# Attention with a routed feed-forward gate: the hand-kept orders of steps replaced, and zeroing moved from VectorE to GpSimd

## Chip, cores and metric

One core of one Trainium2 chip. The metric is the device time of one execution in microseconds (us), from three runs of the kernel before. Engines are named as in the profile: PE is TensorE (PEld its weight loads), DVE VectorE, ACT ScalarE, POOL GpSimd, SP SyncE, which only issues transfers here. SPq is SP's issue queue.

## What is computed

Four batches of 1024 tokens with 128 features. Cut to what matters:

```python
xn = layernorm(x)
q, k, v = split(xn @ w_qkv + b_qkv)        # 16 heads of 8
# heads 0-3: causal over all keys; heads 4-15: causal, window of 32
s = softmax(q k^T / sqrt(8), masked) v @ w_out + b_out
scores = sigmoid(xn @ gate_w.T)            # 16 experts, 4 groups
cw = top 4 of the best 2 groups, normalised, times 2.5
y = sum_e cw_e * Wd_e (silu(Wg_e xn) * (Wu_e xn)) + shared expert
out = x + s * silu(xn + y)
```

## The kernel before

The whole program is five sections in a row: FIRST (constants, weights, and the head of batch 0), BODY three times, LAST. A section is one list of steps. Each engine walks the same list (`walk`) and does its own part of every step, so one list sets the order on all five engines. Between the engines stand semaphores; the eight PSUM banks have a pair each (filled, emptied). Banks 0 to 2 go round for attention steps, 3 to 5 for `xT`, `q`, `k`, `gate`, `weights` and the experts' `up`.

A list is woven from streams (`woven`): a string of letters says from which stream the next step is taken; within a stream the order is fixed. FIRST_ORDER (lines 154), BODY_ORDER (155 to 158) and LAST_ORDER (159 to 161) are these strings. The letters: I constants and weight tiles, P the preparation of a batch, T the routing, V the values, X the experts, A the operands of attention, R the scores and their products with V, C the normalised context, 0 and 1 the two halves of the output.

Steps that are spoken of below, with their lines:

- P: `stats`, `ln` (layer norm on DVE, with one power on POOL, L1223); `xT` (PE transposes L614, ACT evacuates L915, DVE casts L1090, POOL takes the low part L1228); `gate` (PE L646, ACT tanh L926); `q`, `k` (PE L572 to L574, ACT two copies L923 and L924, POOL the low part L1235), after whose second halves SP writes the planes in DRAM (L517); `strips`, `pads`, `kpads` (SP alone: L526, L536, L546, they read the planes back as block-diagonal operands `qpad` and `kpad`); `max` 0.0 to 0.3 (PE L684 and L690, DVE L1178), `maxdone` (POOL L1245).
- I: `fill` (DVE zeroes one half of `kpad`, L1105; the second one also writes a plane of constants, L1108 to L1113, after which SP writes it to DRAM, L500), `setup` (seven ACT operations on constants, L819 to L826, and DVE L958 and L960), `small` (PE L603 and L604, DVE L1154 to L1156), `weights` (nine steps w0.0 to w2.8: PE transposes L596, ACT L840 or L842, DVE `up_lo` for the first six), `vbias`, `ones`.
- T: `route` 0 to 6 (DVE alone, a chain of small operations, from `sc` to `cw`), `cwT` (PE L654, ACT, DVE).
- X: `up` c.t (PE: a row of weights L779 and two products of three matmuls each; ACT L854, L859, L865; POOL L1253), `times` (DVE L1140, POOL L1262), `down` (PE L791).
- A and R in a batch: `qfull` g.c (PE L662 and L663, ACT L929) starts the operands of head group g; `strips`, `pads`, `kpads` of the next group follow on SP; `max` g.n, then `score` g.n (PE, ACT exp L936) and `pv` g.n (PE).

SP goes through its transfers in the order of the list. For group 1 it waits for `qfull` 0.0 to be evacuated (L524), for later groups for steps of the groups before. At the start of a batch PE has `qfull` 0.0 as its first step, and `max` 3.0, the first of the 48 of group 3, as the one that needs the last group of transfers. `qpad` and the first half of `kpad` are zeroed by DVE ahead of everything, `qpad` in `credits` (L953).

Of the kernel before, what the change touches and what calls it, by code (L numbers as in the profile page):

```python
# [16 lines left out]
F32 = mybir.dt.float32  # L17
# [124 lines left out]
def expert_steps(c):  # L142
    out = []
    for t in range(NUP + LAG_DOWN):
# [4 lines left out]
        if t >= LAG_DOWN:  # L149
# [1 line left out]
    return out  # L151


FIRST_ORDER = ("IPIPIPPIPIITTPIIPTTTPPVITTPIVIITTIXXXXIVPPPVPPVXXVPXXIXPVPPVXPXXVVXXX")
BODY_ORDER = ("AAXRRAXXAXPARRAXAXRAXAAAAARPRRAXAAAAAAAXAAXRRAARARAARRRRARAAAAAAAAAAAAARAXARAXRRXRPAXRAXAAAARRRA"
              "AARAAAARAXRRARRARRAAAARXARRRRXARAPAARRXRARRRRXRAAPRAXAAXRARXRRRRRARRARRAAPPARXAXRRRPXRRCRRRXXRRR"
              "RRPRTRRPRXRRRRXRRXRTRRRRPXRRTPTXRRXRTXRRRRXXXRRRPRRRRCTRXRRRRRRRRRRRRPTRPXXRXPPPXRRRTRRRPTRXCXVX"
              "CV00XVXVV1X1VXVPV0XXVXV1XXXXX")
LAST_ORDER = ("AXAXARRRXAXARXXRAAAAAAAXAAARAARRRAARXARAARAAAARRRAAXARRAAAAAAAAAAXAAAXAAARXRRRARAXRAAARARRAAAAAA"
              "RXXARARARXRARARARRRAARARAAARARAXAAXAAXARARXAXAARRARRRRRRRRRXRRRRRRXRAAXRRXRXRXRRRXRRRRRCRRRRRXRX"  # L160
              "RCRRRRRXRRRRRRRRRRRRRRRRRRXRXRRRRRXRRRRRRRRRRRRRRRRRRXXRXXCXCXX0X0X1011")


FIRST_EXPERTS = expert_steps(0) + [("z", 0), ("z2", 0)]
# [127 lines left out]
def build(nc, x, w_qkv, b_qkv, w_out, b_out, gate_w, gate_bias, Wg, Wu, Wd, Ws_g, Ws_u, Ws_d,  # L292
          c32, c16, out):
    with ExitStack() as ctx:
# [3 lines left out]
        def sem(name):  # L298
            return ctx.enter_context(nc.semaphore(name))
# [63 lines left out]
        qpad = sb("qpad", [P, NBLK, 4, BLK], F16)  # L363
        qall = sb("qall", [P, 2, S], F16)
        kall = sb("kall", [P, 2, S], F16)
        kpad = sb("kpad", [P, 2, NBLK, 4, BLK], F16)
# [37 lines left out]
        k32_loaded = sem("k32_loaded")  # L404
# [22 lines left out]
        qpad_loaded = [sem(f"qpad{half}_loaded") for half in range(2)]  # L427
        kpad_loaded = [sem(f"kpad{i}_loaded") for i in range(2)]
        plane_ready = sem("plane_ready")
        planes_written = sem("planes_written")  # L430
        strips_loaded = [sem(f"strips{i}_loaded") for i in range(2)]
        qg_ready = sem("qg_ready")
# [30 lines left out]
        def sections(eng, walk):  # L463

            walk(At(FIRST, 0))
            for b in range(B - 1):
                walk(At(BODY, b))
            walk(At(LAST, B - 1))
# [13 lines left out]
        def _(sp):  # L482
# [12 lines left out]
                return v[b] if isinstance(b, int) else v[bass.ds(b, 1)].rearrange("a p t d -> p (a t) d")  # L495

            sp.wait_ge(plane_ready, 1)
            for u in range(2):
                for w, plane in enumerate((kpad[:, 1].rearrange("p j h q -> p (j h q)")[:, 0:S], maxd[:].rearrange("p j q -> p (j q)"))):
                    sp.dma_start(planes[2 * u + w, :, PARTS - 1, :, :], plane).then_inc(planes_written, 16)  # L500
# [60 lines left out]
        def _(pe):  # L561
# [25 lines left out]
            def walk(at):  # L587
                b, opened = at.b, set()
                for s in at.steps:
                    kind = s[0]  # L590
# [5 lines left out]
                            ins = pe.transpose(ps[:, P * (i - s[2]):P * (i - s[2] + 1)], stage[:, s[1], i, :], ident)  # L596
                        done(at, s, ins)
                    elif kind == "small":
                        pe.wait_ge(k32_loaded, 16)
                        pe.wait_ge(small_loaded, 5 * 16)  # L600
                        pe.wait_ge(small_ready, 1)
                        ps = fill(at, s)
# [62 lines left out]
                    elif kind == "max":  # L665
# [9 lines left out]
                        if g == GLOBAL:  # L675
                            j, c, cols = GM[n]
# [6 lines left out]
                        else:  # L683
                            pe.matmul(ps[:], constbf("identb"), constbf("win0" if n == 0 else "win"), start=True, stop=False,  # L684
                                      skip_group_check=True)
                            for i in range(LOC):
                                j = LOC * n + i
# [6 lines left out]
                    elif kind == "score":  # L694
# [10 lines left out]
                        if g == GLOBAL:  # L705
                            j, h, c, q0, cols = GT[n]
# [17 lines left out]
                    elif kind == "pv":  # L724
# [7 lines left out]
                        if g == GLOBAL:  # L732
# [4 lines left out]
                            for m in range(n - GHEADS + 1, n + 1):  # L737
                                j, h, c, q0, cols = GT[m]
# [54 lines left out]
                    elif kind == "outT":  # L793
# [4 lines left out]
                            ins = pe.transpose(ps[:, P * i:P * (i + 1)], sT[:, CH * c + P * i:CH * c + P * (i + 1)], ident)  # L798
                        done(at, s, ins)

            sections(pe, walk)


# [141 lines left out]
        def _(dve):  # L945
            def credits():

                for r in emptied:
                    dve.sem_inc(r, 1)
                for st in stored:  # L950
                    dve.sem_inc(st, 16)
                dve.memset(ones_row[:], 1.0).then_inc(small_ready, 1)
                dve.memset(qpad[:], 0.0)  # L953

            def setup():

# [100 lines left out]
            def walk(at):  # L1057
# [3 lines left out]
                for s in at.steps:  # L1061
                    kind = s[0]
# [39 lines left out]
                                                  qall[r, GLOBAL % 2, chunk(c)].rearrange("p (j q) -> p j q", q=BLK))  # L1102
                        ins.then_inc(qg_ready, 1)
                    elif kind == "fill":
                        dve.memset(kpad[:, s[1]], 0.0)  # L1105
                        if s[1] == 1:
                            dve.wait_ge(k32_loaded, 16)
                            dve.tensor_reduce(wsum[:, 0:1], ident.rearrange("p (a d) -> p a d", d=HD)[:, :, 0], AX_X, ALU.add)  # L1108
                            dve.drain()
                            dve.tensor_scalar(maxd[:].rearrange("p j q -> p (j q)"), qpad[:].rearrange("p j h q -> p (j h q)")[:, 0:S],  # L1110
                                              wsum[:, 0:1], None, ALU.add).then_inc(plane_ready, 1)
                            dve.wait_ge(fills_ready, 1)
                            dve.tensor_copy(cwT[:], ctxT[:])  # L1113
# [6 lines left out]
                    elif kind == "ctx":  # L1120
                        c, q = s[1], CH * s[1] + QTR * s[2]
# [69 lines left out]
        def _(pool):  # L1191
            def walk(at):
                b = at.b
                if at.section is FIRST:
                    pool.memset(half[:], -0.5)
                    pool.memset(pre[:], 0.0)
                    pool.memset(ctxT[:], 0.0).then_inc(fills_ready, 1)
                    pool.memset(causal[:], 0.0)
                    pool.memset(vg[:], 0.0)
                    pool.drain()  # L1200
                    pool.memset(vg[:, :, :, HD:2 * HD], 1.0).then_inc(fills_ready, 1)
                    pool.drain()
# [142 lines left out]
```

## Time and profile before

| | us |
|---|---|
| median of three runs | 529.96 |
| lowest, highest | 528.85, 534.11 |
| the profiled execution's own time | 530.82 |
| its span, first to last instruction | 529.0 |
| PE busy in the span | 480.5 |
| DVE, ACT, POOL busy | 340.3, 330.3, 265.9 |

Mean granted clock of PE: 0.981. Matmuls are pipelined, so the busy time of PE overlaps itself; the start of one to the start of the next is what one costs. The execution's own time is 1.82 us over its span, and 0.86 us over the median of the runs.

### The profile page before, as it was taken

The numbers are of one execution on the slowest core, as the hardware profiler recorded it, in microseconds if no ns is written. First come the engines' busy times: TensorE is split into PE (matmuls) and PEld (weight loads), VectorE is DVE, ScalarE is ACT, GpSimd is POOL, SyncE is SP. The second block draws the span as 40 slices with busy tenths as digits, with TensorE's granted clock in tenths as the row PEclk, the third lists the DMA queues.
The fourth block names the chain that finished last, engine by engine and source line by source line (L and its number), as shares of the span: only waits on it lengthen the run. The fifth ranks groups of instructions, "written<-read, shape, count | busy, mean of one in ns | idle before, by whom it ended". The sixth has DMA issues, their size and how long they took to land.

```text
span 529.0 us, 10545 instructions
## 1 busy us (share of the span) xinstructions
PE 480.5 (91%) x3804; PEld 289.0 (55%) x3832; DVE 340.3 (64%) x755; ACT 330.3 (62%) x654; POOL 265.9 (50%) x239
## 2 busy tenths in 40 slices
PE   1969988999999988999999998999999987989995
PEld 0756655555457655555446765555456755544442
DVE  6876464885687555777588474877588532686415
ACT  3456744767957544666957546566967556266972
POOL 3227851265736952155745972155744962016623
PEclk9979998999999999999999999999999999899999
DMA  9256383000350575000360396000260187000001
GB/s 216 80 164 115 58 103 64 1 1 2 124 76 0 165 96 82 1 1 1 93 109 0 91 162 89 2 0 1 82 119 2 48 156 97 2 2 0 1 1 40
DMA packets 144077, 32.37 MB, mean 61 GB/s; under 512 B 120966, under 2 KB 136346, under 8 KB 144026
## 3 DMA queue, kind: packets, MB, share of 16 engines
q1 hardware_dynamic: 143696, 31.41, 30.2%
q8 instruction: 30, 0.49, 0.4%
q10 hardware_dynamic: 330, 0.30, 0.3%
q14 instruction: 21, 0.17, 0.1%
HBM read 22.25 MB, written 9.44 MB: 60 GB/s over the span
## 4 chain that ended last, share of the span: by engine, by line
PE 72%; DVE 9%; ACT 6%; issue 6%; SPq 2%; POOL 2%; DMA 1%; POOLq 1%; DVEq 0%; ACTq 0%
PE bank L791 10%; PE bank L739 7%; PE bank L678 6%; PE bank L572 6%; PE bank L574 6%; PE bank L573 6%; PE bank L708 5%; DVE mxp L1176 4%; PE bank L755 4%; PE bank L779 3%; ACT stage L936 2%; PE bank L690 2%; PE bank L720 2%; PE bank L646 2%; PE bank L662 1%
## 5 line engine op out<-in xcount | busy, mean ns | idle before, releaser
L936 ACT ACTIVATE stage<-bank 128x512 f32<-128x512 f32 (+3 forms) x240 | 112.5, 528 | 62.0 <-PE bank L720 32.2
L1253 POOL TENSOR_TENSOR wrow<-wrow,gates 128x512 f32<-128x512 f32 x64 | 82.1, 1283 | 97.1 <-ACT wrow L865 96.9
L1176 DVE TENSOR_REDUCE mxp<-bank 128x1 f32<-128x512 f32 (+4 forms) x192 | 90.3, 518 | 41.1 <-PE bank L681 32.8
L1262 POOL TENSOR_TENSOR hid<-hid,wrow 128x512 f32<-128x512 f32 x64 | 81.8, 1278 | 37.1 <-DVE hid L1140 31.9
L1140 DVE SCALAR_TENSOR_TENSOR hid<-hid,bank 128x512 f32<-128x512 f32 x72 | 48.7, 680 | 60.0 <-PE bank L574 39.9
L791 PE MATMUL bank<-hid,down_w 128*128 128x512 f32 x144 | 77.8, 629 | 0.0
L854 ACT ACTIVATE hid<-bank 128x512 f32<-128x512 f32 x72 | 43.3, 602 | 51.1 <-PE bank L574 50.9
L1245 POOL TENSOR_TENSOR maxd<-mxp,k 128x512 f16<-128x512 f32 x32 | 33.4, 1048 | 79.7 <-DVE mxp L1176 45.7
L678 PE MATMUL bank<-kall,qpad 128*128 128x512 f16 (+4 forms) x192 | 54.0, 331 | 12.6 <-issue 6.8
L572 PE MATMUL bank<-xh,up_hi 128*128 128x512 f32 x144 | 58.3, 405 | 0.0
L708 PE MATMUL bank<-kpad,kall 128*128 128x512 f16 (+3 forms) x192 | 55.3, 330 | 2.0 <-ACT stage L936 0.6
L574 PE MATMUL bank<-xl,up_hi 128*128 128x512 f32 x144 | 56.7, 394 | 0.0
L573 PE MATMUL bank<-xh,up_lo 128*128 128x512 f32 x144 | 56.5, 392 | 0.0
L1178 DVE TENSOR_REDUCE mxp<-bank 128x8 f32<-128x512 f32 x48 | 31.8, 687 | 23.8 <-PE bank L690 23.4
L708 PEld LDWEIGHTS bank<-kpad,kall 128*128 128x128 f16 x192 | 18.0, 97 | 51.7 <-issue 24.1
L859 ACT ACTIVATE gates<-bank 128x512 f32<-128x512 f32 x72 | 43.2, 600 | 1.6 <-POOL wrow L1253 1.3
L739 PE MATMUL bank<-stage,vg 128*32 128x512 f32 (+3 forms) x384 | 40.5, 498 | 0.0
L678 PEld LDWEIGHTS bank<-kall,qpad 128*128 128x128 f16 x192 | 17.2, 98 | 42.7 <-DVE mxp L1176 23.5
L865 ACT ACTIVATE wrow<-bank 128x512 f32<-128x512 f32 x64 | 39.1, 610 | 0.0
L779 PE MATMUL bank<-cwT,pairsel 128*128 128x512 f32 x64 | 33.7, 526 | 0.8 <-ACT wrow L865 0.7
L572 PEld LDWEIGHTS bank<-xh,up_hi 128*128 128x128 f32 x144 | 27.3, 189 | 9.6 <-issue 3.8
L1123 DVE RECIPROCAL denT<-denT 128x256 f32<-128x256 f32 x16 | 27.8, 1745 | 5.1 <-ACT ctxT L893 5.1
(158 smaller groups left out, 884.4 us busy)
## 6 DMA issues: line engine op xcount, KB each, us to landing
planes<-qkh SPq DMA_DIRECT2D x16, 256.0 KB, 3.1
qtmp<-planes SPq DMA_DIRECT2D x16, 256.0 KB, 3.2
kall<-planes SPq DMA_DIRECT2D x16, 256.0 KB, 3.5
qpad<-planes SPq DMA_DIRECT2D x128, 32.0 KB, 2.9
kpad<-planes SPq DMA_DIRECT2D x48, 64.0 KB, 3.3
xin<-in_L_attn_x_dram SPq DMA_DIRECT2D x4, 512.0 KB, 4.6
planes<-qkl SPq DMA_DIRECT2D x8, 256.0 KB, 3.0
xres<-in_L_attn_x_dram SPq DMA_DIRECT2D x4, 512.0 KB, 4.1
```

Of the source, the lines that this page charges most:

```text
L572: pe.matmul(ps[:], w_hi, x_hi, start=True, stop=False)
L573: pe.matmul(ps[:], w_lo, x_hi, start=False, stop=False)
L574: return pe.matmul(ps[:], w_hi, x_lo, start=False, stop=True)
L678: ins = pe.matmul(ps[:, 0:cols], qpad[:, j, :, :], kall[:, g % 2, CH * c:CH * c + cols], start=True, stop=not last, skip_group_check=True)
L708: ins = pe.matmul(ps[:, 0:cols], kall[:, g % 2, P * j:P * (j + 1)], kpad[:, g % 2, q0 // BLK:(q0 + cols) // BLK, h, :], start=True, stop=n ...
L739: ins = pe.matmul(acc[BLK * h:BLK * (h + 1), q0 - CH * c:q0 - CH * c + cols], vg[:, j, h, :], prob[:, (SCORES_BEFORE[g] + m) % NPROB, 0:cols],
L779: done(at, s + (x,), pe.matmul(ps[:], pairsel[:, t, :], cwT[:, chunk(c)], start=True, stop=True))
L791: pe.matmul(banks[Y][:], down_w[:, t, :], hid[:, i % NHID, :], start=(t == 0), stop=(t == NUP - 1)).then_inc(down_done, 1)
L936: act.activation(prob[:, t % NPROB, 0:cols], ps[:, 0:cols], ACT.Exp).then_inc(freed, 1)
L1176: ins = dve.tensor_reduce(mxp[:, c, j:j + 1], ps[:, 0:cols], AX_X, ALU.max)
L1253: pool.tensor_tensor(row, row, gates[:], ALU.mult).then_inc(gated, 1)
L1262: pool.tensor_tensor(hid[:, i % NHID, :], hid[:, i % NHID, :], wrow[:, (EP * c + t) % NWT, :] if t < EP else gates[:], ALU.mult)\
```

## The change

All three strings are replaced by others of the same letters (the streams are the same, so within a stream nothing moves). The zeroing of `qpad` and of both halves of `kpad` goes from DVE to POOL, as 32-bit words; DVE's `fill` 1 waits for the first of these and SP's first plane write for all three (semaphore `pads_zeroed`). PE waits for the constants `k32` once at its start, not in `small`.

```diff
-FIRST_ORDER = ("IPIPIPPIPIITTPIIPTTTPPVITTPIVIITTIXXXXIVPPPVPPVXXVPXXIXPVPPVXPXXVVXXX")
...
+FIRST_ORDER = ("PPIPPIPIIPPTITIPITTIIIITTIVPTPVTTPXXVVVXXVIXIVPXPXIXXPVPPPPPVPXVXXXXX")
...
+        pads_zeroed = sem("pads_zeroed")
...
             sp.wait_ge(plane_ready, 1)
+            sp.wait_ge(pads_zeroed, 3)
...
                     elif kind == "small":
-                        pe.wait_ge(k32_loaded, 16)
                         pe.wait_ge(small_loaded, 5 * 16)
...
+            pe.wait_ge(k32_loaded, 16)
             sections(pe, walk)
...
                 dve.memset(ones_row[:], 1.0).then_inc(small_ready, 1)
-                dve.memset(qpad[:], 0.0)
...
                     elif kind == "fill":
-                        dve.memset(kpad[:, s[1]], 0.0)
                         if s[1] == 1:
+                            dve.wait_ge(pads_zeroed, 1)
                             dve.wait_ge(k32_loaded, 16)
...
                 if at.section is FIRST:
+                    pool.memset(qpad[:].rearrange("p j h q -> p (j h q)").bitcast(F32), 0.0).then_inc(pads_zeroed, 1)
                     pool.memset(half[:], -0.5)
...
+                    if kind == "fill":
+                        pool.memset(kpad[:, s[1]].rearrange("p j h q -> p (j h q)").bitcast(F32), 0.0).then_inc(pads_zeroed, 1)
+                        continue
```

What this moves, at three places. First ACT at the start of the program: `kbf`, `repeat` and `pairsel` are `setup`, `xT` the evacuations of the two transposed halves, `th` that of `gate`. Before:

```order
L819 ACT_TABLE_LOAD
L819 ACTIVATE kbf<-k 128x128
L822 ACTIVATE kbf<-k 128x448
L823 ACTIVATE kbf<-k 128x64
L822 ACTIVATE kbf<-k 128x448
L823 ACTIVATE kbf<-k 128x64
L824 ACTIVATE repeat<-k 128x512
L826 ACTIVATE pairsel<-k 128x1024
L915 ACTIVATE xT<-bank 128x512 x2
```

After:

```order
L917 ACT_TABLE_LOAD
L917 ACTIVATE xT<-bank 128x512
L821 ACTIVATE kbf<-k 128x128
L824 ACTIVATE kbf<-k 128x448
L825 ACTIVATE kbf<-k 128x64
L824 ACTIVATE kbf<-k 128x448
L825 ACTIVATE kbf<-k 128x64
L826 ACTIVATE repeat<-k 128x512
L828 ACTIVATE pairsel<-k 128x1024
L917 ACTIVATE xT<-bank 128x512
L928 ACTIVATE th<-bank 128x128
```

The seven operations of `setup` now stand between the two evacuations. Next PE at the start, from the third `q` or `k` product on: `stage` is a weight tile, `wqk_hi` and `wqk_lo` belong to `q` and `k`, `wv` to the values, `cw` to the routing's result. Before:

```order
L630 MATMUL bank<-wv,xT 128x128 x4
L596 MATMUL bank<-k,stage 128x128 x4
L572 MATMUL bank<-xh,wqk_hi 128x512
L573 MATMUL bank<-xh,wqk_lo 128x512
L574 MATMUL bank<-xl,wqk_hi 128x512
L596 MATMUL bank<-k,stage 128x128
L639 MATMUL bank<-vn_hi,repeat 128x384
L640 MATMUL bank<-vn_lo,repeat 128x384
L596 MATMUL bank<-k,stage 128x128 x8
L654 MATMUL bank<-k,cw 16x128 x8
```

After:

```order
L598 MATMUL bank<-k,stage 128x128 x18
L631 MATMUL bank<-wv,xT 128x128 x4
L574 MATMUL bank<-xh,wqk_hi 128x512
L575 MATMUL bank<-xh,wqk_lo 128x512
L576 MATMUL bank<-xl,wqk_hi 128x512
L574 MATMUL bank<-xh,wqk_hi 128x512
L575 MATMUL bank<-xh,wqk_lo 128x512
L576 MATMUL bank<-xl,wqk_hi 128x512
L640 MATMUL bank<-vn_hi,repeat 128x384
L641 MATMUL bank<-vn_lo,repeat 128x384
L655 MATMUL bank<-k,cw 16x128 x8
```

The second half of `q` and of `k`, from which SP's plane writes come, now stands behind 18 weight transposes in a row, among them w2.0 and w2.4. Third PE in the first BODY, from `max` 2.0 (L684 and L690) towards `max` 3.0: L715 and L720 are a `score`, L791 is `down`, L662 and L663 are `qfull`. Before:

```order
L690 MATMUL bank<-kall,qpad 128x64 x8
L791 MATMUL bank<-hid,down_w 128x512
L715 MATMUL bank<-kbf 128x512
L720 MATMUL bank<-qall,kpad 128x64 x8
L684 MATMUL bank<-kbf 128x512
L690 MATMUL bank<-kall,qpad 128x64 x8
L684 MATMUL bank<-kbf 128x512
L690 MATMUL bank<-kall,qpad 128x64 x8
L715 MATMUL bank<-kbf 128x512
L720 MATMUL bank<-qall,kpad 128x64 x8
```

After:

```order
L691 MATMUL bank<-kall,qpad 128x64 x8
L792 MATMUL bank<-hid,down_w 128x512
L716 MATMUL bank<-kbf 128x512
L721 MATMUL bank<-qall,kpad 128x64 x8
L716 MATMUL bank<-kbf 128x512
L721 MATMUL bank<-qall,kpad 128x64 x8
L716 MATMUL bank<-kbf 128x512
L721 MATMUL bank<-qall,kpad 128x64 x8
L716 MATMUL bank<-kbf 128x512
L721 MATMUL bank<-qall,kpad 128x64 x7
```

The four scores of group 1 now all stand ahead of `max` 2.2 and 2.3. The steps that stand between `qfull` 0.0 and `max` 3.0 are the same ones in both kernels, in every batch; only their order differs. SP's list of transfers, 103 rows, is the same but for the line numbers.

## Rows read from the trace of the kernel before

**Rows 1.** Stage, length; PE, PEld, DVE, ACT, POOL busy; clock; DMA share, GB/s.

```profile
0.00:57.70 57.70, 39.25 (x190) 31.12 (x193) 40.83 (x116) 28.47 (x51) 25.61 (x36) 0.94 0.55 132
57.70:85.10 27.40, 23.50 (x321) 15.98 (x324) 13.16 (x37) 16.64 (x31) 17.04 (x15) 1.00 0.69 105
85.10:180.20 95.10, 93.33 (x626) 53.95 (x630) 70.44 (x148) 64.19 (x131) 50.56 (x43) 0.98 0.17 37
302.40:327.50 25.10, 22.86 (x319) 15.73 (x321) 12.91 (x36) 14.98 (x28) 14.85 (x13) 1.00 0.84 148
```

**Rows 2.** Timeline of SP and PE in the first batch: first and last transfers, then max 3.0.

```profile
59.66 0.34 SPq L526 DMA_DIRECT2D qtmp<-planes  x1
...
79.35 5.98 SPq L536 DMA_DIRECT2D qpad<-planes  x8
...
85.11 0.18 PE L678 MATMUL bank<-kall,qpad 128*128 128x32 f16 x1 [1.40 <-issue]
```

**Rows 3.** Timeline 0 to 16 us (start, duration, engine, line, operation, idle before).

```profile
0.73 0.43 SPq L483 DMA_DIRECT2D xin<-in_L_attn_x_dram  x1
...
1.23 0.95 POOL L1197 MEMSET ctxT<- 128x1024 f32 x1
...
4.50 0.31 ACT L819 ACTIVATE kbf<-k 128x128 bf16<-128x128 f32 x1
...
6.12 1.57 DVE L1066 BATCH_NORM_STATS2 top<-xin 128x6 f32<-128x128 f32 x8
...
6.46 1.04 ACT L826 ACTIVATE pairsel<-k 128x1024 fp32r<-128x1024 f32 x1
...
12.55 2.37 PE L614 MATMUL bank<-k,xin 128*128 128x128 f32 x8 [3.65 <-DVE xin L967]
...
14.96 0.60 ACT L915 ACTIVATE xT<-bank 128x512 f32<-128x512 f32 x1 [0.66 <-PE bank L614]
```

**Rows 4.** The tile xin, its transfers in the first 60 us.

```profile
DMA to landing us min/median/max: 4.7/4.9/5.0
```

**Rows 5.** Timeline 16 to 40 us: gate, routing, the second halves, transfers, experts.

```profile
16.42 3.43 PE L646 MATMUL bank<-turned,xT 128*128 128x16 f32 x16
...
18.35 1.28 DVE L964 TENSOR_TENSOR up_lo<-bank,up_hi 128x512 fp32r<-128x512 f32 x2
...
20.20 0.23 DVE L967 TENSOR_SCALAR sc<-th 128x128 f32<-128x128 f32 x1 [0.57 <-ACT th L926]
...
26.46 2.44 POOL L1235 TENSOR_TENSOR qkl<-sT,qkh 128x512 f16<-128x512 f32 x2 [1.64 <-ACT qkh L924]
26.48 1.28 DVE L964 TENSOR_TENSOR msk<-msk,gm 128x128 f32<-128x128 f32 x1
...
29.32 0.69 ACT L923 ACTIVATE sT<-bank,turned 128x512 f32<-128x512 f32 x1
...
33.53 0.69 PE L639 MATMUL bank<-vn_hi,repeat 128*128 128x384 f32 x1 [4.13 <-DVE vn_lo L964]
...
35.79 0.29 DVE L1053 SCALAR_TENSOR_TENSOR cw<-msk,wsum 128x128 f32<-128x128 f32 x1
...
36.97 4.54 SPq L536 DMA_DIRECT2D qpad<-planes  x8
...
39.64 0.40 PE L779 MATMUL bank<-cwT,pairsel 128*128 128x512 f32 x1
```

**Rows 6.** Transfers by line, the row of qpad (last number: us to landing).

```profile
qpad<-planes SPq DMA_DIRECT2D x128, 32.0 KB, 2.9
```

**Rows 7.** Timeline of PE: max 0.2, and qfull 0.0 at the end of FIRST.

```profile
50.72 0.38 PE L684 MATMUL bank<-kbf 128*128 128x512 bf16 x1
...
57.72 0.38 PE L662 MATMUL bank<-qtmp,k 128*128 128x512 f16 x1
```

**Rows 8.** Busy time in a stretch after a wait of PE (columns as in rows 1).

```profile
31.60:38.30 6.70, 4.77 (x20) 3.77 (x21) 4.86 (x15) 2.03 (x4) 0.22 (x1) 0.50 0.69 217
```

**Rows 9.** Line L967 of DVE: one operation over the four batches (ns min/median/max).

```profile
L967 DVE TENSOR_SCALAR gm<-cnt x8: 168/178/920, 25.8 to 384.8; 128x32 f32<-128x32 f32 x8
```

More of the change, by code:

```diff
@@ L151, in expert_steps @@
     return out
-FIRST_ORDER = ("IPIPIPPIPIITTPIIPTTTPPVITTPIVIITTIXXXXIVPPPVPPVXXVPXXIXPVPPVXPXXVVXXX")
[L155 to L161, printed above, removed]
+FIRST_ORDER = ("PPIPPIPIIPPTITIPITTIIIITTIVPTPVTTPXXVVVXXVIXIVPXPXIXXPVPPPPPVPXVXXXXX")
+BODY_ORDER = ("AAAXRRRXAPRXXXAAAAAAAXRXAAARARPRAAXAAAAARXAXRRRRRAAAAARRRAAAAAAAARAAAAAAXAAAXRRRRXAPRAXXAAAARRRA"
+              "AAAARAAXRRARARARRRARAAAXXRARRRARRAPRAAXARRRRRXRRAAPAXAAXRRRRRXAAARRRRRRAAXRAPPAXRRPRXRRRXRXRTRRR"
+              "RRPRRTPRRRRRXRRTXRRRXXRPRRRRXRXRRRRRPPTRCTRXTXRRRRXRXCRRPRXTPRRRRPPRRRRRRRRXRXXPRRRRRXRTTRPCXXVX"
+              "V0XVC0VXVXVXV1V1VXXP0X1VXXXXX")
+LAST_ORDER = ("AAXXARRRRRAXAXXAARRXAARAAAARAXAXAAARRARAARRXAAAARARRAAAAAAAAAAAAAAXAAAXARAXRRRAAXARARRARARRAAAAA"
+              "RXAXARAARARARARRRRAARRAAAARXAAXARAXARXARAXAAAXAARRRRRRRXRRRXRRRRRRRRAAXRXRXRRXRRRRXXRRRRRRRRRRRX"
+              "RCRRRXRRRRRRCRRRRXRRRRRRRRXRRRRRRXRRXRRRRRRRRRRRRRRRRRXRXXX0XCCX0X1X011")
 FIRST_EXPERTS = expert_steps(0) + [("z", 0), ("z2", 0)]
```

## The prediction

> **What bounds the kernel now.** I read busy time first: PE is busy 480.5 of 529.0 us and no other engine over 65%, so only PE's 48.5 us without work can be won, and the question is where they lie. Busy time by stage answers it [rows 1]. From the start to `qfull` 0.0 of batch 0 PE is busy 39.3 of 57.7 us: 18.4 us lost. In each batch a first stage, from `qfull` 0.0 to `max` 3.0, costs 2 to 5 us (27.40 - 23.50 = 3.9, 25.10 - 22.86 = 2.2). The rest of a batch is all but full: 93.33 of 95.10.
>
> The first stage has a bound of its own. The timeline shows SP issuing without a pause from 59.66 until 79.35 + 5.98 = 85.33, and `max` 3.0 starting at 85.11, after a wait [rows 2]; SP is bound by its own issues, 38 of them in 25.7 us, 0.68 each. PE waits at the end of this stage, so an order can only move the wait, unless it puts more work of PE into the stage.
>
> In the head the timeline shows the chain: the tokens land, DVE normalises them, PE transposes, ACT evacuates [rows 3], `gate`, then DVE's routing from `sc` to `cw`, during which PE waits 4.13 us for DVE; beside it the second halves of `q` and `k`, whose planes SP writes and reads back as `qpad` [rows 5]. PE then runs from the experts' first weight row at 39.64 [rows 5] to `qfull` 0.0 at 57.72 [rows 7].
>
> **The change part by part, head.** (1) DVE loses three memsets. `xin` is issued at 0.73 [rows 3] and lands 4.7 later [rows 4], at 5.43; statistics began at 6.12 [rows 3], when DVE's second memset was over. Now 5.45: -0.65, and PE can transpose at 11.9 instead of 12.55. POOL gains three memsets of 2048 words. Its 1024 words take 0.95 [rows 3], so 2048 about 1.8. The first delays POOL's start from 0.7 to 2.5 and its other fills to 5.5; its power is wanted at about 8: hidden. The second follows right behind POOL's power and lies beside DVE's last small operations before `xin`. Another small operation of DVE, `gm`, takes 0.178 mostly and 0.920 at its longest [rows 9], and `msk` took 1.28 beside POOL's `qkl` [rows 5]: DVE can be held until POOL is done. The memset would hold it for at most what is left of 1.8 when DVE gets there, 1.4. No row shows this for a memset; I take 0 and keep 1.4 for the range. The third follows POOL's work on the second `xT`, ahead of the low part of `q`, which is wanted at about 24: hidden.
>
> The Trainium skill (SBUF — State Buffer, Who interferes with whom) speaks against this part: a VectorE instruction in a two-port mode contends with any GpSimd instruction, one with two SBUF inputs only with a GpSimd instruction that reads SBUF, and who starts first holds the ports. By that rule the small `tensor_scalar` before `xin` would wait for the memset and the sum would be 1.4 higher. The trace agrees as far as it goes (`msk` at 1.28), and no run so far shows a memset doing it.
>
> (2) ACT. `setup` took from 4.50 to 6.46 + 1.04 = 7.50, 3.0 us in which ACT had nothing else to do [rows 3]. Now it stands between the two evacuations of `xT`. The first half is transposed 2.37 / 2 = 1.2 us after 11.9, its evacuation (0.60) ends at 13.7, `setup` at 16.7, the second evacuation at 17.3; before it ended at 14.96 + 0.60 = 15.56 [rows 3]. `gate` waits for it, and for `small`, whose copies DVE now makes behind its cast of that half (0.8 in all): 18.1 instead of 16.42. So `sc` starts at 21.9 instead of 20.20 [rows 5]: +1.7.
>
> (3) DVE between `sc` and `cw`. `up_lo` of weight tiles are woven in: before one of 128 columns and two of 512, now two and four. A pair of 512 takes 1.28 [rows 5], so two more and a small one (0.28 by size and overhead, an estimate) cost +1.56. The first of them must wait: its tile is behind `q` on PE, and its copy on ACT behind the two copies of `q`, which come to 24.7 by the durations above, when DVE is there at 23.5; with a smaller wait at w0.8: +1.45. Against this, `msk` took 1.28 beside POOL's `qkl` [rows 5], some 1.0 over its size. POOL has no `qkl` there now: -1.0, and -0.8, an estimate from the same row, for the operations beside the next `qkl`. `cw` is ready at 36.08 + 1.7 + 1.56 + 1.45 - 1.8 = 39.0: **+2.9**.
>
> (4) PE and the second halves. PE comes to w2.0 after w1.8; its bank is w1.0's, which DVE empties only behind routing part 3, by the shifts above at 33.0. So PE waits again some 3.5 us, instead of the 4.13 before [rows 5]. Then eight transposes (1.7), the values' product (1.7), and the second halves of `q` and `k`, six matmuls. After the wait before, the granted clock was 0.50 in 31.6 to 38.3 [rows 8], the lower level (1.2 GHz); I take it for this stretch too: 2.6. ACT starts on the last `k` at 39.3 instead of 29.32 [rows 5]: **+10.0**. Everything that SP does from there shifts by as much, so `qpad` is issued from 47.0 instead of 36.97 [rows 5]; its second half's last transfer is issued 4.0 later and lands after 2.9 [rows 6], with up to 0.6 more in this stretch: 53.9 to 54.5. `max` 0.2 waits for it. Before, this load had 6 us to spare and `max` 0.2 ran at 50.72 [rows 7].
>
> (5) The end of FIRST is the later of two. By the loads: from `max` 0.2 to `qfull` 0.0 took 57.72 - 50.72 = 7.0 [rows 7]; one value step (0.4) is now ahead of it, 6.6 stay; 54.2 + 6.6 = 60.8. By the experts: their first weight row 2.9 later, 42.5, and then 18.1 as before: 60.6. So `qfull` 0.0 comes at 60.8: **+3.1**. From below, `q` and `k` at full clock (-1.2) and 1 us out of the experts' 18.1 give +1.5; from above, the memset's 1.4 and a stretch at half speed give +6.
>
> **Batches.** The steps of PE between `qfull` 0.0 and `max` 3.0 are the same in both kernels, SP's list is the same, and SP's releases (`qfull` 0.0, `max` 1.1, `score` 0.3, `qfull` 1.1, `max` 2.3) still come before SP wants them: `max` 2.3 moves behind three scores of some 0.45, to about 80, and SP gets to it at 82. So 0 for the stage. After it PE is 98% busy; the weaving of `max` 3, `score` 3 and the experts changes in many places and by nothing I can sign. Its bounds: at best the 1.8 us of each such stage (-6 in all with the last), at worst as much (+6); I take 0. The last steps of the output go as before (`proj` 0 earlier, but what ends last is the second half): 0.
>
> **Sum.** 530.8 (the profiled execution) + 3.1 = 533.9; that execution lies 0.86 over the median of the runs, so for the median 529.96 + 3.1 = **533.1**. A measurement of this kernel tells about 1% (5.3 us) from no change.
>
> **Rivals.** *The longer waits take the clock (slower).* Place: PE at `max` 0.2, before `qfull` 0.0. If `qpad` lands at 54.5 or later PE waits over 2 us, and the next stretch runs at 0.50 [rows 8] as that after the 4.13 us did; 6.6 us of work at half speed for half its length is +3.3. [...] For it: the loads shift by 10 us and had 6 to spare. Against: PE may still be busy with experts until 54. 529.96 + 3.1 + 3.3 = 536.4, and 537.8 where the memset holds DVE too.
>
> *Nothing moves (same).* The head's +3.1 is covered: the experts after `cwT` are packed closer and the routing needs no longer. For it: rows of PE between 39.6 and 57.7 have small waits. Against: three causes in a row delay `cw`. 530.
>
> *The new weave wins in the batches (faster).* The stage after `max` 3.0 gives back 1.5 in each of four, and the wait of the first stage is not SP's alone, so that a third of its some 15 us goes: 529.96 + 3.1 - 6 - 5 = 522. For it: after `max` 3.0 PE still lacks 1.8 us and runs at 0.98 of the clock [rows 1]. Against: SP issues without a pause [rows 2], which no order mends.
>
> **How the numbers follow.** Forecast 0.45, its own range 531 to 536; clock rival 0.25; nothing 0.17; faster 0.13. Faster by over 1%: 0.11 of the last. Slower by over 1% (535.3): 0.09 of the forecast and 0.24 of the clock rival, 0.33. Within 1%: 0.56. The range takes in most of both sides: 526.0 to 538.5.
>
> **What would show it.** In the profile after: statistics at 5.45; the second evacuation of `xT` at 16.7 behind `pairsel`; `gate` at 18.1; `cw` at 39.0; `qpad` issued from 47; `max` 0.2 at 54 after a wait for `qpad`; `qfull` 0.0 at 60.8; from there to `max` 3.0 again 25 to 27.5 us with PE waiting at its end, and 94 to 96 to the next `qfull` 0.0. The forecast is wrong if `cw` comes before 37, or if a stage of a batch is over 1 us shorter or longer than in [rows 1].

## The result, and the profile after

The changed kernel takes 537.18 us (median of 4 runs, 536.35 to 538.38) beside 529.89 for the kernel before: a ratio of 1.0136, interval 1.0096 to 1.0176. On another chip it took 536.27 beside 530.25: 1.0102, interval 1.0062 to 1.0141. So it is slower, by 1.0 to 1.4%. The forecast was 533.1, with 531 to 536 as its own range; 537.2 lies above that, and inside the stated 526.0 to 538.5 only because that range was widened for the rivals.

The profiled execution took 537.52 with a span of 535.7. Busy time by stage of the kernel after (columns: stretch, length; PE, PEld, DVE, ACT, POOL busy; clock; DMA share, GB/s):

```profile
0.00:62.86 62.86, 38.82 (x191) 30.37 (x193) 38.45 (x113) 28.51 (x53) 33.01 (x41) 1.00 0.50 121
62.86:88.95 26.09, 22.83 (x322) 15.88 (x325) 12.66 (x37) 14.77 (x28) 15.05 (x13) 1.00 0.73 111
88.95:183.52 94.57, 92.58 (x624) 53.72 (x628) 71.71 (x148) 64.41 (x133) 50.49 (x43) 0.98 0.17 37
307.48:334.69 27.21, 24.60 (x321) 16.55 (x324) 12.38 (x37) 13.92 (x27) 15.30 (x13) 0.94 0.79 138
```

Against [rows 1], the head is 5.2 us longer (62.86 for 57.70) with the same work of PE in it (38.82 for 39.25): PE lacks work for 24.0 us instead of 18.4. The long stage behind it has kept its length, 94.6 for 95.1. The two short ones shown are 26.1 and 27.2 for 27.4 and 25.1: each differs by more than the 1 us that the prediction allowed, but one down and one up. From `qfull` 0.0 to the end of the span it is 472.8 us for 471.3. So 5.2 of the 6.7 us that the span has grown by lie in front of `qfull` 0.0. The head of the kernel after, in its timeline (start, duration, engine, line, operation, idle time before it and what ended it):

```profile
0.72 1.80 POOL L1196 MEMSET qpad<- 128x2048 f32 x1 [0.29 <-POOLq L1338]
...
5.65 1.64 DVE L1067 BATCH_NORM_STATS2 top<-xin 128x6 f32<-128x128 f32 x8 [3.75 <-DMA xin<-in_L_attn_x_dram]
...
8.34 1.64 POOL L1228 TENSOR_TENSOR y<-ve,half 128x8 f32<-128x8 f32 x1 [2.95 <-DVE ve L968]
9.93 1.80 POOL L1208 MEMSET kpad<- 128x2048 f32 x1
...
10.50 1.26 DVE L968 TENSOR_SCALAR nw<-nw 128x8 f32<-128x8 f32 x1
11.83 0.17 DVE L965 TENSOR_TENSOR rstd<-y,nw 128x8 f32<-128x8 f32 x1
...
16.87 1.04 ACT L828 ACTIVATE pairsel<-k 128x1024 fp32r<-128x1024 f32 x1
17.82 0.57 ACT L917 ACTIVATE xT<-bank 128x512 f32<-128x512 f32 x1
...
19.34 3.57 PE L647 MATMUL bank<-turned,xT 128*128 128x16 f32 x16 [3.31 <-DVE gb L1157]
...
23.25 0.23 DVE L968 TENSOR_SCALAR sc<-th 128x128 f32<-128x128 f32 x1 [0.44 <-ACT th L928]
...
39.73 0.29 DVE L1054 SCALAR_TENSOR_TENSOR cw<-msk,wsum 128x128 f32<-128x128 f32 x1
```

The statistics begin when the tokens land, the first gain. At 9.93 POOL starts the memset of `kpad`'s first half; a DVE operation on eight numbers a partition, whose neighbours take 0.17, then takes 1.26 and ends with the memset at 11.7. In the kernel before it took 0.17 as well:

```profile
10.89 0.17 DVE L967 TENSOR_SCALAR nw<-nw 128x8 f32<-128x8 f32 x1
```

The second evacuation of `xT` waits until ACT has made its tables (`pairsel` is the last). `gate`, 16.42 before [rows 5], is at 19.34, `sc` at 23.25 for 20.20, and `cw` is ready at 40.02 for 36.08.

Transfers and the end of FIRST in the kernel after:

```profile
39.10 0.69 ACT L925 ACTIVATE sT<-bank,bq 128x512 f32<-128x512 f32 x1 [0.61 <-PE bank L576]
...
40.26 0.69 ACT L925 ACTIVATE sT<-bank,turned 128x512 f32<-128x512 f32 x1
40.45 2.32 POOL L1240 TENSOR_TENSOR qkl<-sT,qkh 128x512 f16<-128x512 f32 x2 [10.54 <-ACT qkh L926]
...
43.45 0.47 PE L780 MATMUL bank<-cwT,pairsel 128*128 128x512 f32 x1 [0.90 <-DVE cwT L965]
...
44.77 0.88 SPq L519 DMA_DIRECT2D planes<-qkl  x1
...
49.18 0.34 SPq L528 DMA_DIRECT2D qtmp<-planes  x1
...
50.04 4.40 SPq L538 DMA_DIRECT2D qpad<-planes  x8
...
54.66 0.39 PE L691 MATMUL bank<-kall,qpad 128*128 128x32 f16 x8 [1.43 <-DMA qpad<-planes]
...
56.17 0.39 PE L685 MATMUL bank<-kbf 128*128 128x512 bf16 x1 [0.22 <-DMA qpad<-planes]
...
62.86 0.38 PE L663 MATMUL bank<-qtmp,k 128*128 128x512 f16 x1
```

The experts' first weight row is 3.8 later than before (39.64, [rows 5]), and in front of `max` 0.0 stands a wait of 1.43 for `qpad` that was not there. From the weight row to `qfull` 0.0 it takes 19.41 instead of 57.72 - 39.64 = 18.08.

### The profile page after: what moved, and what is told of

It reads as the page before. It is cut to its first block, busy times and chain, and to the rows that moved or that the text cites. A ratio compares the mean times of both kernels' runs of the same rounds, so it can differ in the third digit from the quotient of the medians.

```text
span 535.7 us, 10544 instructions
## 1 busy us (share of the span) xinstructions
PE 479.3 (89%) x3805; PEld 289.4 (54%) x3832; DVE 342.9 (64%) x752; ACT 328.4 (61%) x654; POOL 272.9 (51%) x242
## 4 chain that ended last, share of the span: by engine, by line
PE 66%; DVE 9%; ACT 6%; issue 6%; SPq 6%; DMA 5%; DVEq 1%; POOL 1%; POOLq 0%; ACTq 0%
PE bank L792 9%; PE bank L574 6%; PE bank L740 6%; PE bank L679 6%; PE bank L576 5%; PE bank L575 5%; PE bank L709 5%; PE bank L756 4%; DVE mxp L1177 3%; ACT stage L938 3%; SPq L538 3%; DMA kall<-planes 3%; PE bank L780 3%; PE bank L721 2%; SPq L548 2%
## 5 line engine op out<-in xcount | busy, mean ns | idle before, releaser
L792 PE MATMUL bank<-hid,down_w 128*128 128x512 f32 x144 | 79.6, 639 | 0.0
L740 PE MATMUL bank<-stage,vg 128*32 128x512 f32 (+3 forms) x384 | 39.4, 496 | 0.0
L1240 POOL TENSOR_TENSOR qkl<-sT,qkh 128x512 f16<-128x512 f32 x16 | 18.9, 1179 | 35.0 <-ACT qkh L926 35.0
L931 ACT ACTIVATE qall<-bank 128x512 f16<-128x512 f32 x32 | 18.1, 596 | 23.2 <-PE bank L664 23.2
```

The lines of the kernel that those rows point to most:

```text
L740: ins = pe.matmul(acc[BLK * h:BLK * (h + 1), q0 - CH * c:q0 - CH * c + cols], vg[:, j, h, :], prob[:, (SCORES_BEFORE[g] + m) % NPROB, 0:cols],
L792: pe.matmul(banks[Y][:], down_w[:, t, :], hid[:, i % NHID, :], start=(t == 0), stop=(t == NUP - 1)).then_inc(down_done, 1)
```

## The experiments

In all of them "head" is the start of `qfull` 0.0 in the profiled execution. Kernels with the same FIRST and the same zeroing differ in it: 62.86, 63.35 and 62.76 (after, e13, e2), 57.72 and 56.88 (before, e3), 56.78 and 58.24 (e1, e12). So a head alone says nothing below some 1 us. `gate` repeats within 0.3 in each of these groups; `sc` within 0.2 in the first, and it moved by 0.65 and 0.47 in the two others. The expected times below were written on the scale of the first chip; on the chips of the runs the kernel before took 532.25 (e1, e2, e3, e6), 530.81 (e4, e5, e8, e9) and 530.25 (e12, e13, e15), so they are to be read as ratios. The milestones, read from each timeline (us; `cw` is its end):

| kernel | gate | sc | cw | weight row | qpad issued | head | ratio, interval |
|---|---|---|---|---|---|---|---|
| before | 16.42 | 20.20 | 36.08 | 39.64 | 36.97 | 57.72 | 1 |
| POOL zeroes, old orders (e1) | 15.85 | 19.71 | 35.65 | 38.65 | 36.41 | 56.78 | 1.0004, 0.9977 to 1.0032 |
| new batches only (e3) | 16.43 | 19.55 | 35.15 | 38.81 | 36.56 | 56.88 | 0.998, 0.9945 to 1.0015 |
| all but FIRST (e12) | 16.12 | 20.18 | 36.07 | 40.17 | 37.72 | 58.24 | 1.0022, 0.9998 to 1.0046 |
| orders only, DVE zeroes (e15) | 18.23 | 22.15 | 39.44 | 42.20 | 48.23 | 61.05 | 1.0046, 1.0018 to 1.0074 |
| new FIRST, POOL zeroes (e2) | 19.25 | 23.16 | 39.93 | 43.07 | 49.72 | 62.76 | 1.0087, 1.0057 to 1.0117 |
| after | 19.34 | 23.25 | 40.02 | 43.45 | 50.04 | 62.86 | 1.0136, 1.0096 to 1.0176 |
| after, again (e13) | 19.42 | 23.34 | 40.60 | 43.95 | 50.61 | 63.35 | 1.0102, 1.0062 to 1.0141 |
| tables early (e4) | 18.00 | 21.91 | 38.68 | 41.52 | 48.15 | 61.10 | 1.0075, 1.0050 to 1.0100 |
| kpad zeroed early (e5) | 18.47 | 22.38 | 39.16 | 42.60 | 49.32 | 62.26 | 1.0059, 1.0028 to 1.0089 |
| both early (e6) | 16.71 | 20.62 | 37.90 | 40.67 | 46.97 | 59.99 | 1.0059, 1.0028 to 1.0090 |
| q and k early (e8) | 19.39 | 23.30 | 41.50 | 44.90 | 41.34 | 63.57 | 1.0114, 1.0074 to 1.0154 |
| all three early (e9) | 16.72 | 20.63 | 38.57 | 43.03 | 38.47 | 61.63 | 1.0066, 1.0040 to 1.0092 |

**Which part of the change costs?** Three kernels take one part each.

```diff
 e1: the code of after, and of the kernel before:
+FIRST_ORDER = ("IPIPIPPIPIITTPIIPTTTPPVITTPIVIITTIXXXXIVPPPVPPVXXVPXXIXPVPPVXPXXVVXXX")
 (with its BODY_ORDER and LAST_ORDER)
 e2: the code of after, with BODY_ORDER and LAST_ORDER of before
 e3: the code of before, with BODY_ORDER and LAST_ORDER of after
```

> The zeroing on POOL with the three old order strings. In the old order POOL zeroes the first half of kpad ahead of its power, so nothing should hold DVE there; the statistics start 0.5 us earlier, and DVE loses 1.8 us between the transposed halves. Head theory (the new FIRST order costs the time): qfull 0.0 within 1 us of the 57.72 us of before, the time 529 to 530.5. Rival (the move of the zeroing costs the time, through POOL holding DVE up): qfull 0.0 at 59 or later, the time 531.5 or more.

> The zeroing on POOL and the new FIRST order, with the old BODY and LAST orders. Head theory: qfull 0.0 at 62.9 us as in the changed kernel, and most of the loss is there: 533.5 to 535.5. Rival (the new orders of the batches cost the larger part): 531 to 532.5.

> The kernel before with the new BODY and LAST orders alone; zeroing on DVE, old FIRST. Head theory: within 1.5 us of before, 529 to 531.5, qfull 0.0 at 57.7. Rival (the batches): 533 or more. The faster case of the prediction would be 526 or less here.

e2 has the head of the kernel after (62.76) and is slower by 0.87%; e1 and e3 can't be told from the kernel before. So the loss comes with the new FIRST_ORDER. In e1 POOL clears the first half of `kpad` at 5.52, ahead of its power, and the small operation on `nw` takes 0.17, as expected (where the rest of the gain goes is told in the last section). It is the new order, in which two `P` stand ahead of the first `I`, that puts the memset behind the power.

**The two missing cells.** e12 is the kernel after with the old FIRST_ORDER; e15 has all new orders but lets VectorE zero, and e13 is the kernel after itself.

```diff
 e15: the code of before, with the three new orders and
+            pe.wait_ge(k32_loaded, 16)
             sections(pe, walk)
```

> The changed kernel (POOL zeroes, new BODY_ORDER and LAST_ORDER) with one part undone: the old FIRST_ORDER. Theory (the loss is the beginning, made by the new FIRST_ORDER; the batches and the zeroing are each worth nothing that adds up): qfull 0.0 at 56.7 to 57.8, stages of 26 to 28.5, median 0.3% below to 0.3% above the kernel before. Rival (the new batches cost 1 to 2 us once POOL zeroes, which is the rest of the changed kernel's 7 us): median 0.3 to 0.6% above the kernel before, with the extra time in the stages or behind them.

> The kernel before with the three new orders and TensorE's wait for the constants ahead of its list, so VectorE still zeroes qpad and kpad. Theory (the new FIRST_ORDER costs what it costs by itself, and the zeroing by POOL brings 0.5 us at the start and gives 1.1 back by holding nw): nw 0.17, statistics at about 6.1, the first half of kpad zeroed between the two halves of xin on VectorE (1.76), sc at 23 to 24, no long operation on maxd, qfull 0.0 at 62.3 to 63.5. Rival (the new FIRST_ORDER only works with VectorE free of the memsets): both memsets add to the path, sc 2 us or more later, qfull 0.0 at 64.5 or later.

> The changed kernel itself once more, on the chip of the two others, as their scale. Theory: qfull 0.0 at 62.7 to 63.0, the beginning of fixed length, median 0.9 to 1.4% above the kernel before, since the beginning alone is 5.1 us (1.0%). Rival (the batches of the changed kernel are slower by a fixed 1.5 us): ratio 1.3% or more again.

e12 is the kernel before within 0.8 us in each milestone and 0.2% in time; its head, 58.24, is 0.4 over its expected range. Behind the head it takes 471.3 us, as the kernel before, which speaks against its rival (the batches cost something once POOL zeroes), but the interval, up to 0.46%, does not exclude that. e13's head, 63.35, is over its range too (62.7 to 63.0): heads are less fixed than I took them to be. Its ratio of 1.0102 is under the 1.3% of its rival, and its interval is not.

In e15 the new order alone costs 3.3 us of head, less than its theory had it (61.05, not 62.3 to 63.5), with the statistics at 5.62 where 6.1 was expected and `sc` at 22.15 where 23 to 24 was: the memset on VectorE does no harm. VectorE there makes it between the halves of `xin`:

```profile
5.62 1.65 DVE L1067 BATCH_NORM_STATS2 top<-xin 128x6 f32<-128x128 f32 x8 [1.58 <-DMA xin<-in_L_attn_x_dram]
...
10.49 0.17 DVE L968 TENSOR_SCALAR nw<-nw 128x8 f32<-128x8 f32 x1
...
12.47 1.76 DVE L1106 MEMSET kpad<- 128x2048 uint32 x1 [0.38 <-issue]
14.15 0.93 DVE L968 TENSOR_SCALAR xin<-xin,mv,rstd 128x128 f32<-128x128 f32 x4
...
15.77 1.04 ACT L827 ACTIVATE pairsel<-k 128x1024 fp32r<-128x1024 f32 x1
16.71 0.57 ACT L916 ACTIVATE xT<-bank 128x512 f32<-128x512 f32 x1
```

The memset delays the second half of `xin`, but ACT is making its tables until 16.8 and could not evacuate that half earlier: it is hidden. And the statistics start at 5.62 here too. So under the new order the zeroing by POOL gains nothing at the start and delays everything from `xin` on by 1.1 us (gate 19.34 for 18.23). Under the old FIRST_ORDER the same edit changes nothing in the head (57.5 on average in e1 and e12, 57.3 in before and e3); under the new one it adds 1.9 (63.0 on average of three, against 61.05, which is one profile). In time e15 and e13, on the same chip, are 1.0046 and 1.0102, with intervals that just overlap.

**The terms of the head.** Two edits put ACT's tables ahead of its list, and the memset of `kpad`'s first half ahead of POOL's; e6 has both, e4 and e5 one each.

```diff
 e4, ACT:
+                if at.section is FIRST:
+                    (the code of "setup": kbf, repeat, pairsel)
...
                     if kind == "setup":
-                        (the same code)
                         continue
 e5, POOL:
+                    pool.memset(kpad[:, 0]..., 0.0).then_inc(pads_zeroed, 1)
                 for s in at.steps:
...
+                    if kind == "fill" and s[1] == 0:
+                        continue
```

> The changed kernel, but ACT does setup ahead of its list, and POOL zeroes the first half of kpad ahead of its power. Head theory: gate comes at 16.1 to 16.6 us instead of 19.34, DVE's small tensor_scalar before xin takes 0.17 instead of 1.26, and everything behind it moves up by about 3: qfull 0.0 at 59.5 to 60.5 instead of 62.9, the time 534 to 535. Rival (the place of the second halves of q and k behind the weight tiles alone sets the end of the head, whatever comes before it): qfull 0.0 stays at 62 or later, 536.5 or more.

> The changed kernel with one edit: ScalarE makes its small tables (`setup`) ahead of its list, so no longer between the two evacuations of `xT`. It still has the 1.25 us of VectorE's table operation beside POOL's memset of kpad (1.1 more than before). Theory (three terms add up: tables between the evacuations, memset beside VectorE, late q and k products; the first two together gave back 2.9 us of the 5.1 in the run with both): second evacuation of xT at 15.4 to 15.8, gate at 17.3 to 17.8, first weight row of the values 1.3 to 1.8 us earlier than in the changed kernel, first query product qfull 0.0 at 61.0 to 61.5. Rival (what was gained by both came from the memset alone, the tables lie beside a wait for the loads of x): second evacuation at 17 or later, qfull 0.0 at 62.6 to 62.9.

> The changed kernel with one edit: POOL zeroes the first half of kpad ahead of its list, before the power and y. Theory: the VectorE operation on nw takes 0.17 instead of 1.26, everything from the x8 product on is 1.1 us earlier, qfull 0.0 at 61.6 to 61.9 (62.86 in the changed kernel). Rival (the power waits for POOL, and y is as late as before by the memset moved ahead of it): x8 product within 0.3 of the changed kernel's 12.08, qfull 0.0 at 62.6 to 63.1.

Against the kernel after, e4 takes 1.34 off `gate`, `sc` and `cw` and 1.76 off the head; e5 takes 0.87, 0.87, 0.86 and 0.60 (its tokens landed 0.2 later, statistics at 5.86 for 5.65; the operation on `nw` takes 0.17 again); e6 takes 2.6 off `gate` and `sc`, 2.1 off `cw`, whose last operation there lasts 1.15 beside POOL's `qkl`, and 2.87 off the head. Both causes are shown by `gate` and `sc`, and each rival falls. The head of e4 lies in its range; e5's fell 0.4 short of its own, `gate` in e6 came 0.1 behind its range, and `gate` in e4 came at 18.00 for 17.3 to 17.8, since the next thing in line is late too: DVE's `wqk_lo` lasts 1.35 (0.42 in the kernel before) beside POOL's `xl` and holds up its cast of the second half.

```profile
14.49 0.60 ACT L918 ACTIVATE xT<-bank 128x512 f32<-128x512 f32 x1 [6.99 <-PE bank L615]
...
15.51 0.60 ACT L918 ACTIVATE xT<-bank 128x512 f32<-128x512 f32 x1 [0.41 <-PE bank L615]
15.63 1.26 POOL L1234 TENSOR_TENSOR xl<-xT,xh 128x512 fp32r<-128x512 f32 x1 [3.82 <-DVE xh L1092]
15.82 1.35 DVE L962 TENSOR_TENSOR wqk_lo<-hid,wqk_hi 128x256 fp32r<-128x256 f32 x1
17.09 0.41 DVE L1092 CAST xh<-xT 128x512 fp32r<-128x512 f32 x1
```

These are rows of e4. The second evacuation starts 1.0 behind the first instead of 3.4, ends at 16.11, and its cast waits until 17.09.

**The late second halves of `q` and `k`.** e8 moves the two `P` back behind the weight tile of eight; e9 does this on top of e6.

```diff
-FIRST_ORDER = ("PPIPPIPIIPPTITIPITTIIIITTIVPTPVTTPXX...
+FIRST_ORDER = ("PPIPPIPIIPPTITIPIPPTTIIIITTIVTVTTPXX...
```

> The changed kernel with one edit: the last q and k products stand right behind the weight tile of eight, as in the kernel before, not 10 us later. Theory (the loads of qpad that they hold back cost 1.4 to 1.6 us, the rest is the chain of gate, value weights and experts): last sT at about 31.5, qpad's loads issued at 40 to 42, no wait of TensorE for qpad at max 0.0, qfull 0.0 at 61.0 to 62.0. Rival A (the loads set the end alone): qfull 0.0 at 59 or earlier. Rival B (the work moved ahead only pushes the gate's evacuations and the experts back): qfull 0.0 at 62.5 or later.

> All three edits: tables ahead of the list, first half of kpad zeroed ahead of it, last q and k products right behind the weight tile of eight. Theory (three terms are the whole 5.1 us of the beginning): qfull 0.0 at 57.5 to 58.7, median within 0.4% of the kernel before. Rival (the order of the other steps, up tiles and value work among the power products, costs something of its own): qfull 0.0 at 59.3 or later, median 0.5% above the kernel before.

The loads come as the theory says, 8.7 us earlier, and the wait for `qpad` goes. But the head is no shorter, 63.57, so rival B holds and A falls. `cw` is 1.48 later, and the rows of e8 show where that comes from: with `q` and `k` POOL's `qkl` has moved forward too, and now lies beside the routing.

```profile
32.23 2.52 POOL L1240 TENSOR_TENSOR qkl<-sT,qkh 128x512 f16<-128x512 f32 x2 [2.27 <-ACT qkh L926]
32.77 0.77 DVE L965 TENSOR_TENSOR gt<-msk,top 128x128 f32<-128x128 f32 x1
...
33.66 1.24 DVE L965 TENSOR_TENSOR pre<-msk,top 128x128 f32<-128x128 f32 x1
```

In the kernel after, `gt` and `pre` take 0.29 and 0.28 there. `gt` starts only 0.05 later in e8, what follows `pre` 1.49 later. From the weight row to `qfull` 0.0 it takes 18.67 instead of 19.41, which gives back 0.74.

e9 is 1.6 us worse than e6, not quite by the same trade. `gt` and `pre` take 0.94 and 1.24 where e6 has 0.29 and 0.28, but `cw`'s own operation is short again, so `cw` is 0.67 later. More goes between `cw` and the weight row, 4.46 for 2.77:

```profile
37.96 0.69 PE L640 MATMUL bank<-vn_hi,repeat 128*128 128x384 f32 x1 [2.32 <-DVE vn_lo L966]
...
38.76 1.91 PE L655 MATMUL bank<-k,cw 128*16 128x128 f32 x8
```

PE's granted clock in e9 is 0.50 (1.2 GHz) from 34 to 42, and the eight products of L655 take 1.91; in e6 it is 1.00 from 38 to 42, and they take 1.04. Behind the weight row 0.72 comes back, 18.60 for 19.32.

So the late loads cost some 0.7 us. That stretch, from the weight row to `qfull` 0.0, repeats well: 18.07 to 18.13 in the four profiles with the old FIRST_ORDER, 19.3 to 19.7 in six with the new one (18.85 in e15), 18.60 and 18.67 in e9 and e8. What the late second halves keep free, a routing without `qkl` beside it, is worth more. The theory of three terms that add up is wrong in its third term, and e9's rival is right in its numbers.

Of the head's 5.1 us, e6 leaves 2.27 by its profile: `sc` is 0.42 later than in the kernel before, `sc` to `cw` takes 17.28 for 15.88, `cw` to the weight row 2.77 for 3.56, and from there 19.32 for 18.08. No experiment undoes the second of these, the larger number of `up_lo` in the routing; it is read from the rows alone.

## Why the prediction was wrong where it was

The sign of the forecast was right and its size was not: +3.1 us for the head, where +5.1 and +5.6 came in the two profiles. The rest of the program, from `qfull` 0.0 to the end of the span, took 471.3 us before, and 472.8 and 472.7 after. With the new batches it lay between 469.2 (e5) and 474.8 (e3), with the old ones between 471.3 and 473.1 (e1). My own mark, a stage over 1 us shorter or longer than in [rows 1], is passed by both short stages (-1.3 and +2.1); but the first one is 27.4, 27.4 and 27.1 us with the old batches (before, e1, e2) and 26.1 to 27.6 with the new ones (after, e12, e13, e15, e3, e6), so an order is not seen to make that difference. That SP's issues bound this stage holds: in the kernel after its first transfer starts 1.31 behind `qfull` 0.0 (1.94 before) and the 38 take 25.0 us (25.7 before), together the 1.3 that the first stage is shorter by. So the batches' 0 stands within some 2 us; the 1.5 us by which the kernel after is over its head can't be put down to an order. The ratios follow the heads: for the twelve kernels above, the head's difference over 529 us and the measured ratio agree within 0.4%.

**Step 1, POOL's memset: mis-sized, about half of the head's miss.** The head came at 62.86 for 60.8. I took 0 for the memset, between 0 and 1.4; it measured 1.26 - 0.17 = 1.09, and all that follows is later by it. The statistics came at 5.65 for 5.45, and the gain there (0.47) needs no POOL: e15 has it from the order alone (5.62), e1 from the zeroing alone (5.55; 6.03 in e12, where the tokens landed later). The Trainium skill (SBUF — State Buffer, Who interferes with whom) says that a VectorE instruction in a two-port mode, which `tensor_scalar` can enter, is blocked for the whole of a GpSimd instruction that issued first. One with two SBUF inputs, it says, contends only with a GpSimd instruction that reads SBUF; a memset only writes. The trace agrees: the `tensor_scalar` was held until the memset's end (11.76 and 11.73), while the two `tensor_tensor` before it, 0.17 each beside the same memset, were not. e5 and e15, where no memset lies beside it, have 0.17. I had this rule and the bound of 1.4 in hand and weighed a missing row as zero.

**Step 2, `setup` between the evacuations: right.** `gate` was forecast at 18.1 and came at 19.34, that is 18.1, the memset's 1.1 and 0.1. The tables of `setup` were indeed in the way: e4 gives 1.34 back at `gate`.

**Step 3, `sc` to `cw`: right in sum, and nearly in its parts.** Forecast 39.0 - 21.9 = 17.1, measured 40.02 - 23.25 = 16.8. More `up_lo` +1.49 (forecast 1.56), the first wait 1.10 (1.45 with the smaller one), contention gone -2.0 (1.8): `msk` 0.29 for 1.28, `pre` 1.38 for 2.24, `cmp` 0.72 for 0.91. e8, which brings `qkl` back beside the routing, pays 1.4 for it at `gt` and `pre`. DVE also stands idle for 0.48 behind `sc`, which was not forecast.

**Step 4, the second halves: the shift of SP's part failed.** ACT started on the last `k` at 40.26, forecast 39.3; `qpad` was issued at 50.04, forecast 47.0. From that `sT` to the issue it took 7.65 before and 9.78 after. "Everything that SP does from there shifts by as much" is wrong: before, the evacuations of the two second halves began 2.9 us apart, and SP wrote the planes of the first while the second was made. These are the rows of the kernel before:

```profile
26.39 0.69 ACT L923 ACTIVATE sT<-bank,bq 128x512 f32<-128x512 f32 x1
28.93 0.52 SPq L517 DMA_DIRECT2D planes<-qkh  x1
...
33.05 0.61 SPq L517 DMA_DIRECT2D planes<-qkl  x1
36.12 0.34 SPq L526 DMA_DIRECT2D qtmp<-planes  x1
```

Now they begin 1.16 apart and POOL makes both `qkl` back to back (2.32, until 42.77). SP's last write is issued 4.5 after `sT` (3.7 before), and `qtmp`, which needs what was written, 4.4 after that (3.1 before). The other runs bear this out: where the two evacuations begin 2.9 to 3.5 us apart these two times are 3.7 to 3.8 and 3.1 to 3.2 (before, e3, e12), at 2.2 apart 3.8 and 3.65 (e1), at 1.28 they are 4.4 and 3.9 to 4.0 (e8, e9), at 1.15 they are 4.5 and 4.4 to 5.2 (the other seven). The spread of the last shows that the distance is not its only cause. PE's wait for DVE was forecast at 3.5; it came as 1.60 and 2.82.

**Step 5, the later of two: right as a form.** By the loads, `max` 0.2 to `qfull` 0.0 took 6.69, forecast 6.6, but from 56.17, not 54.2. That start is 2.0 late where the issue of `qpad` was 3.0 late: from there to `max` 0.2 I had 7.2, and it took 6.1, so one error took off from the other. By the experts, the weight row came at 43.45, forecast 42.5; with 18.1 behind it that is 61.55. The two are still close, which is why e8 gains nothing: it takes away the one and, by `qkl` beside the routing, makes the other later.

**The clock rival did not happen,** although its 536.4 and 537.8 lie close to the measurement. Its place was `max` 0.2 after a wait of over 2 us. PE waited 1.43 at `max` 0.0 and 0.22 at `max` 0.2, the granted clock from 54 to `qfull` 0.0 was 1.00, and the eight products of 128x64 take 0.40. That the measured time lies between this rival's two is chance: it was reached by other terms, the memset, the bunched writes, and the later `cw`. What the rival names, PE at half its rate behind a long wait, does occur elsewhere: in the kernel after behind its wait of 2.82 us, as the last section shows, and in e9 behind one of 2.32. "Nothing moves" falls with e2, "the new weave wins" with the stages. What stays open is the length of the stages after `max` 3.0 to 0.5 us: no experiment here resolves it.

None of the kernels tried is faster than the kernel before by more than can be measured; the nearest, e3 at 0.998, has 1 in its interval.

## What to carry to other kernels

Price work moved to another engine under the order that it will run in. The same memset is free ahead of POOL's power, free on DVE while ACT makes tables, and costs 1.1 us behind the power, beside one small operation on the chain. When a price has bounds of 0 and 1.4 and one rule that picks the upper, take the upper and look for what would make it 0. And when a step on the chain is taken later, look at whether what it feeds still comes spread out: two steps close together pay for a queue that they didn't share before, here with 2.1 us more from `sT` to the issue of `qpad`. Moving such a step back is no free gain, since what other engines do for it moves along: here POOL's `qkl`, onto DVE's routing.

## What the runs showed that I had not expected

PE's rate and the recorded clock did not agree. In the kernel after, the granted clock is 1.00 from 31.0 to 38.9, the upper level of 2.4 GHz, and yet the products behind PE's wait of 2.82 us start slow:

```profile
31.00:38.90 7.90, 5.08 (x22) 4.48 (x21) 6.77 (x31) 2.62 (x6) 0.00 (x0) 1.00 0.00 0
```

```profile
34.16 1.94 PE L598 MATMUL bank<-k,stage 128*128 128x128 f32 x8 [2.82 <-DVE up_lo L965]
...
37.45 0.77 PE L574 MATMUL bank<-xh,wqk_hi 128*128 128x512 f32 x1
38.03 0.63 PE L575 MATMUL bank<-xh,wqk_lo 128*128 128x512 f32 x1
38.45 0.61 PE L576 MATMUL bank<-xl,wqk_hi 128*128 128x512 f32 x1
38.88 0.42 PE L574 MATMUL bank<-xh,wqk_hi 128*128 128x512 f32 x1
39.14 0.40 PE L575 MATMUL bank<-xh,wqk_lo 128*128 128x512 f32 x1
39.37 0.40 PE L576 MATMUL bank<-xl,wqk_hi 128*128 128x512 f32 x1
```

The same product takes 0.63 and then 0.40; the starts are 0.42 apart and then 0.23. That is half the rate, so PE was at the lower of its two levels, 1.2 GHz, until about 38.9, though the record has 1.00. The Trainium skill (TensorE: Matmul & The Clock Gate; Wait — 56ns, not 53.3ns?, and Seeing it yourself) gives for 512 columns starts of 0.427 us apart at the lower level and 0.216 at the upper, and warns that the clock's trace events on trn2 are not to be trusted one by one; this trace agrees with both. In e2, with the same instructions there, the record has 0.50 (1.2 GHz) from 34 to 38, after a wait of 3.80, and the products take 0.77, 0.51 and then 0.40. In e15 the six products take 0.47, 0.39, 0.40, 0.40, 0.39 and 0.40. So here the distance between like matmuls is better evidence of PE's rate than the clock's row. My step 4, which took PE at half speed for all six products (2.6 us), was right for the first three; the six took 37.45 to 39.60, 2.15 us. This may also be part of why e15's head is 1.2 shorter than e5's: e15's last `q` is evacuated 1.46 us earlier than e5's, 0.60 of it from an earlier weight tile, the rest mostly from its three products, which take 0.77, 0.63 and 0.62 in e5.

A second one: DVE's operation on `maxd` took 0.49 before and 2.97 in the kernel after beside POOL's `xl` and its second memset of `kpad` (3.21 in e1 and e12, 0.49 in e15). There it cost nothing on the chain, since `sc` waited for ACT's `th` another 0.44 us behind it. Under the old FIRST_ORDER it did. These are rows of e1, and then of the kernel before:

```profile
14.45 3.21 DVE L1111 TENSOR_SCALAR maxd<-qpad,wsum 128x1024 f16<-128x1024 f16 x1
...
18.18 0.41 DVE L1091 CAST xh<-xT 128x512 fp32r<-128x512 f32 x1
```

```profile
15.14 1.76 DVE L1105 MEMSET kpad<- 128x2048 uint32 x1 [0.37 <-issue]
...
18.01 0.42 DVE L1090 CAST xh<-xT 128x512 fp32r<-128x512 f32 x1
```

In e1 DVE is spared the 1.76 of its memset and started 0.5 us earlier, but `maxd` takes 2.7 more, and the cast of the second half of `xT` comes as late as before. That is where, in e1 and e12, the gain of zeroing on POOL went.
